# Moving the next graph's first norm, the mask transposes and the folds of gathered rows in an eight-graph GNN kernel

**Profile.** The page is one execution under the profiler, slowest core; times in us unless marked ns, Lnnn a source line. Parts: engine busy times, 40 slices in busy tenths (PEclk is TensorE's granted clock), DMA queues, the critical chain, the costliest instruction groups (busy, mean ns, idle before and its releaser), DMA issues.

```text
span 2848.3 us, 41080 instructions
## 1 busy us (share of the span) xinstructions
PE 2102.0 (74%) x12074; PEld 1038.6 (36%) x12074; DVE 1983.9 (70%) x6081; ACT 1236.1 (43%) x1521; POOL 1579.7 (55%) x1608
## 2 busy tenths in 40 slices
PE   2111576987789876987689876987689876987698
PEld 1100353335423453335423452335423552334323
DVE  8433567876788777876788777877788667735563
ACT  3200332674336632673336532573337522572254
POOL 4777777746677366736676366737676367200000
PEclk9999976997779976998779876998779986997799
DMA  5556447724574345624574345534583247310010
GB/s 167 115 64 50 83 68 105 85 77 87 75 107 85 80 67 96 84 77 81 85 96 91 76 66 97 82 97 62 84 96 94 38 47 102 26 52 1 22 24 8
DMA packets 121935, 213.58 MB, mean 75 GB/s; under 512 B 41508, under 2 KB 67240, under 8 KB 121704
## 3 DMA queue, kind: packets, MB, share of 16 engines
q0 software_dynamic: 51200, 104.96, 33.8%
q1 hardware_dynamic: 61288, 72.35, 8.0%
q10 hardware_dynamic: 9216, 33.56, 3.5%
HBM read 176.75 MB, written 8.39 MB: 65 GB/s over the span
## 4 chain that ended last, share of the span: by engine, by line
PE 56%; DVE 14%; issue 11%; ACT 9%; POOL 7%; DMA 2%; SPq 1%; ACTq 0%; DVEq 0%; POOLq 0%
PE ps L1434 8%; PE ps L1541 8%; POOL rows L435 7%; PE ps L1528 7%; PE ps L1530 7%; PE ps L1504 7%; PE ps L1447 3%; DVE junk L818 3%; ACT U L1120 3%; PE ps L1449 2%; ACT outT L988 2%; PE ps L1490 2%; PE ps L1392 1%; ACT U L1106 1%; DMA U<-ones 1%
## 5 line engine op out<-in xcount | busy, mean ns | idle before, releaser
L435 POOL DMA_INDIRECT rows<-hscr,idx x1600 | 1578.5, 987 | 863.7 <-issue 791.8
L1120 ACT ACTIVATE U<-ps 128x1024 f32<-128x1024 f32 x512 | 521.7, 1024 | 352.9 <-PE ps L1530 345.7
L826 DVE CUSTOM_DVE_ANT_0 junk<-ps,mb 128x512 bf16<-128x512 f32 x768 | 511.2, 691 | 141.9 <-PE ps L1504 136.2
L1528 PE MATMUL ps<-U 99*128 99x512 bf16 x1024 | 396.6, 387 | 17.9 <-ACT U L1106 15.8
L1530 PE MATMUL ps<-mT,identbig 128*128 128x512 fp8e4 x1024 | 394.5, 385 | 0.0
L1504 PE MATMUL ps<-U 96*128 96x512 bf16 x768 | 298.2, 390 | 12.7 <-DVE mxp L826 4.8
L1541 PE MATMUL ps<-U,vaug 128*17 128x512 f32 x2048 | 270.1, 598 | 36.2 <-ACT U L1120 35.6
L1434 PE MATMUL ps<-haug,U 128*128 128x131 f32 x2048 | 274.0, 293 | 0.0
L1434 PEld LDWEIGHTS ps<-haug,U 128*128 128x128 f32 x2048 | 272.7, 207 | 3.4
L753 DVE SCALAR_TENSOR_TENSOR U<-U,dcs,ps 128x1024 f32<-128x1024 f32 x128 | 163.2, 1277 | 132.4 <-PE ps L1449 78.5
L1333 PE MATMUL ps<-ident,agg 128*128 128x128 f32 x64 | 22.0, 344 | 264.4 <-DVE xA L663 170.3
(11 more groups left out here) (182 smaller groups left out, 3045.0 us busy)
## 6 DMA issues: line engine op xcount, KB each, us to landing
adjk<-in_adj SPq DMA_DIRECT2D x64, 512.0 KB
adjm<-in_adj ACTq DMA_DIRECT2D x64, 512.0 KB
rows<-hscr,idx POOLq DMA_INDIRECT x1600
U<-parts SPq DMA_DIRECT2D x768, 32.0 KB
x<-in_x SPq DMA_DIRECT2D x8, 512.0 KB, 5.3
hscr<-hA SPq DMA_DIRECT2D x8, 512.0 KB, 5.6
out_x<-U SPq DMA_DIRECT2D x8, 512.0 KB, 3.6
U<-ones SPq DMA_DIRECT2D x64, 6.0 KB
```

The source lines that it names most:

```text
L435: pool.indirect_dma_start(out=rows[:, t % 2, k * C:(k + 1) * C], out_offset=None, in_=hscr[par][:, :], in_offset=bass.IndirectOffsetOnAxis ...
L826: V.tensor_tensor_reduce(out=junk[:, 0, n * HALF:(n + 1) * HALF], in0=ps[:, MXB + n, :], in1=mb[:, t, n * HALF:(n + 1) * HALF], scale=1.0, ...
L1120: A.activation(PT3[:, n % 2, 2 * m:2 * m + 2, :], ps[:, 2 * m:2 * m + 2, :], ACT.Exp).then_inc(p_ready.sem, 1)
L1528: M(o, stackk[0:KS, h, k * P:(k + 1) * P], stackq[0:KS, h, ih * HALF:(ih + 1) * HALF], start=True, stop=False)
```

**Starting point.**

| what | value |
|---|---|
| median of 3 runs | 2851.29 us (2845.53 to 2852.54) |
| the profiled execution's own time | 2850.19 us |
| its span | 2848.3 us |
| mean granted TensorE clock | 0.863 |
| busy: PE, DVE, ACT, POOL | 74%, 70%, 43%, 55% of the span |
| chain that ended last: PE, DVE, issue, ACT, POOL, DMA | 56%, 14%, 11%, 9%, 7%, 2% |

**Task.**

```python
h = relu(layernorm(x));  x = x + L0(adj, h)   # first 25 neighbours of each row: max of their h rows, then a 256->128 linear, relu
h = relu(layernorm(x));  x = x + L1(h, adj)   # additive attention: softmax over adj of relu(s_i + d_j), times h W, then elu
h = relu(layernorm(x));  x = x + L2(h, adj)   # additive attention with leaky relu (0.2), no elu
h = relu(layernorm(x));  x = x + L3(h, adj)   # 8-head dot-product attention under the mask, output projection
# x: (8, 1024, 128) f32, adj: (8, 1024, 1024) int32
```

**Change tried.** Three things are moved. The next graph's first norm is applied and transposed beside the output projection (into banks 2 and 3), its relu follows the attention's evacuation, and its destination product (`add_rows`) follows the output projection; three of the first four mask transposes go into the next stage. The folds of gathered rows are placed earlier: tile 0 in the last head group of the graph before, tile 1 at logits 1 to 3, tile 2 from logit 4 on, tile 3 where tile 2 was, tile 4 ahead of the Q/K/V products. In both additive layers the column-sum term for empty rows, the first two mask products and the neighbour layer's output product are put ahead of the shift rows. Besides these, the layer norm's application for l = 1 and 2 is split between VectorE (4 tiles) and ScalarE (4 tiles), the elu drops one pass, and the Q/K parts are made by halves with head 0's K part stored by ScalarE's queue. The diff is cut to its core.

```diff
@@ SyncE: load_stacks
                 for h in range(H):
+                    sp.dma_start(stackk[KQ:KS, h, :], ones3[:, :]).then_inc(stacked[h].sem, 16)
+                for h in range(H):
                     for n, (side, part) in enumerate(PART_ORDER):
+                        if h == 0 and side == 1:
+                            continue
...
-                    sp.dma_start(stackk[KQ:KS, h, :], ones3[:, :]).then_inc(stacked[h].sem, 16)
@@ VectorE
+            def apply_low(g, l):
+                dve.wait_ge(ch_lnB.sem, ch_lnB.of(g, (l + 1) * LN_STEPS))
+                dve.wait_ge(hT_full.sem, hT_full.of(g, 2 * l))
+                for t in range(4):
+                    last = V.tensor_scalar(xn[:, t, :], xB[:, t, :], lnB[:, t, 9:10], lnB[:, t, 11:12], ALU.mult, ALU.add)
+                last.then_inc(xn_low.sem, 1)
@@ add_out, l == 0
-                        for t in range(t0, t1):
-                            last = V.tensor_scalar(y[:, t * C:(t + 1) * C], pv[:, t - t0, 0:C], rden[:, t:t + 1],
-                                                   None, ALU.mult)
+                        last = V.tensor_tensor(
+                            y[:, t0 * C:t1 * C].rearrange("p (t c) -> p t c", c=C), pv[:, :, 0:C],
+                            rden[:, t0:t1].rearrange("p (t a) -> p t a", a=1).broadcast_to([P, t1 - t0, C]), ALU.mult)
...
-                    V.tensor_scalar(ym, y, 0.0, None, ALU.min).then_inc(ym_ready.sem, 1)
@@ qkv
+                rest(0, 0, 1)
+                rest(0, 1, 2)
+                rest(1, 0, 3)
+                low(0, 0, 4)
+                rest(1, 1, 5)
+                low(0, 1, 6)
+                low(1, 0, 7)
+                low(1, 1, 8)
@@ stages
-                    elif jt == 1:
-                        beside(finish_rows, 0, 1 - par)
-                    elif jt == 2:
+                    elif jt in (1, 2):
+                        beside(fold_rows, 1, jt - 1)
+                        if jt == 2:
+                            beside(finish_rows, 0, 1 - par)
+                    elif jt == 3:
+                        beside(fold_rows, 1, 2)
                         ahead(scales_A)
-                    elif jt in (3, 4):
-                        beside(fold_rows, 1, jt - 3)
+                    elif jt == 4:
+                        beside(fold_rows, 2, 0)
                     elif jt == 5:
                         ahead(make_key, 0, ABANK)
-                        beside(fold_rows, 1, 2)
+                    elif jt == 6:
+                        beside(fold_rows, 2, 1)
...
-                beside(reduce_rows, 0)
...
+                beside(fold_rows, 2, 2)
...
                 norm_rows_B(g, 1)
-                beside(reduce_rows, 2)
+                apply_low(g, 1)
+                beside(reduce_rows, 3)
                 beside(finish_rows, 1, 1 - par)
                 add_max(g, 1)
...
                 ahead(make_key, 3, ABANK)
-                beside(reduce_rows, 3)
                 add_out(g, 1)
                 norm_rows_B(g, 2)
+                apply_low(g, 2)
+                beside(reduce_rows, 4)
                 beside(finish_rows, 3, 1 - par)
                 qkv(g)
-                beside(reduce_rows, 4)
...
+                ahead(reduce_rows, 0)
                 ahead(make_key, 7, ABANK)
                 beside(norm_rows_B, 0)
-                ahead(lists, 3, par, 0, ROUNDS)
+                ahead(lists, 3, par, 0, ROUNDS + 2)
                 normalise(g)
@@ ScalarE: stages
-                norm_B(g, 0)
-                take_x(g)
-                relu_T(g, 0)
+                mask_T(g, 1)
+                mask_T(g, 2)
                 add_evac(g, 0)
+                mask_T(g, 3)
+                add_rows_evac(g, 0)
...
                 out_copy(g, 3)
+                beside(apply_first, 0)
                 beside(mask_T, 0)
-                beside(mask_T, 1)
+                beside(apply_first, 1)
                 att_evac(g)
-                beside(mask_T, 2)
-                beside(mask_T, 3)
+                beside(relu_T, 0)
@@ TensorE: add_attend
-                    if jt == 0:
-                        pe.wait_ge(cs_ready.sem, cs_ready.of(g, l + 1))
...
                 masks(0)
                 masks(1)
+                pe.wait_ge(cs_ready.sem, cs_ready.of(g, l + 1))
+                empty_sums(0)
+                beside_tile(-1)
+                c_rows(g, l)
                 pe.wait_ge(c3row_ready.sem, c3row_ready.of(g, l + 1))
...
+                    if jt == 1:
+                        empty_sums(1)
+                        empty_sums(2)
...
                 weigh(T - 1)
-                for n, (t0, t1) in enumerate(ADD_TILES):
-                    for t in range(t0, t1):
-                        o = ps[:, OUTB + n, (t - t0) * AW:(t - t0 + 1) * AW]
-                        last = M(o, erow[:, t * P:(t + 1) * P], colsum[:, :], start=False, stop=(t == t1 - 1))
-                    last.then_inc(pv_full.sem, 1)
@@ TensorE: stages
-                trans_x(g, 0)
+                add_rows(g, 0)
+                mask_T(g, 2)
                 add_proj(g, 0)
+                mask_T(g, 3)
+                add_sources(g, 0)
                 add_colsum(g, 0)
...
-                c_rows(g, 0)
-                beside(agg_out, 0)
...
-                project(g, lambda step: beside(mask_T, step))
+                def next_graph(step):
+                    if step == 0:
+                        beside(mask_T, 0)
+                    if step == 2:
+                        beside(trans_x, 0)
+                        beside(mask_T, 1)
+
+                project(g, next_graph)
```

More of the change, by code:

```diff
@@ L260, in build @@
         ch_lnB = count("ch_lnB", 3 * LN_STEPS)
-        xn_ready = count("xn_ready", 3 * 2)
+        xn_ready = count("xn_ready", 4)
+        xn_low = count("xn_low", 2)
         proj_full = count("proj_full", 2)
@@ L282, in build @@
         x_ready = count("x_ready", 2)
-        q_full = count("q_full", 1)
-        k_full = count("k_full", 1)
+        q_full = count("q_full", 2)
+        k_full = count("k_full", 2)
         v_full = count("v_full", 1)
         v_ready = count("v_ready", 1)
-        qk_act = count("qk_act", 4)
-        qk_dve = count("qk_dve", 4)
+        qk_act = count("qk_act", 8)
+        qk_dve = count("qk_dve", 8)
         stacked = [count(f"stacked{h}", 16 * STACK_DMAS) for h in range(H)]
@@ L362, in load_stacks @@
                 for h in range(H):
+                    sp.dma_start(stackk[KQ:KS, h, :], ones3[:, :]).then_inc(stacked[h].sem, 16)
+                for h in range(H):
                     for n, (side, part) in enumerate(PART_ORDER):
+                        if h == 0 and side == 1:
+                            continue
                         if h == 0 and n < 4:
-                            sp.wait_ge(qk_act.sem, qk_act.of(g, n + 1))
+                            sp.wait_ge(qk_act.sem, qk_act.of(g, (2, 5, 6, 8)[n]))
                         elif h == 0:
-                            sp.wait_ge(qk_dve.sem, qk_dve.of(g, n - 1))
-                        stack = (stackq, stackk)[side]
+                            sp.wait_ge(qk_dve.sem, qk_dve.of(g, (6, 8)[n - 4]))
+                        elif h == 1 and n == 1:
+                            sp.wait_ge(qk_act.sem, qk_act.of(g, 8))
+                            sp.wait_ge(qk_dve.sem, qk_dve.of(g, 8))
                         for m, term in enumerate(TERMS):
                             if term[side] == part:
-                                sp.dma_start(stack[m * D:(m + 1) * D, h, :],
+                                sp.dma_start((stackq, stackk)[side][m * D:(m + 1) * D, h, :],
                                              parts[h * D:(h + 1) * D, side, part, :]).then_inc(stacked[h].sem, 16)
-                    sp.dma_start(stackk[KQ:KS, h, :], ones3[:, :]).then_inc(stacked[h].sem, 16)
             def store(g):
@@ L722, in add_max @@
                                            accum_out=dmx[:, t:t + 1]).then_inc(amax_done.sem, 1)
-                add_cols(g, l)
+                    if t == T - 2:
+                        add_cols(g, l)
                 ch = Chain(ch_c, g, CH_C * l + 1)
@@ L792, in qkv, with rest, low @@
             def qkv(g):
[L794 to L797, removed]
+                def rest(side, n, after):
+                    half = slice(n * HALF, (n + 1) * HALF)
+                    dve.wait_ge(qk_act.sem, qk_act.of(g, after))
+                    V.scalar_tensor_tensor(out=qkr[:, side, half], in0=ps[:, 2 - 2 * side + n, :], scalar=bqk[:, side:side + 1],
+                                           in1=parts[:, side, 0, half], op0=ALU.add, op1=ALU.subtract).then_inc(qk_dve.sem, 1)
+                def low(side, n, after):
+                    half = slice(n * HALF, (n + 1) * HALF)
+                    dve.wait_ge(qk_act.sem, qk_act.of(g, after))
+                    V.tensor_tensor(parts[:, side, 2, half], qkr[:, side, half], parts[:, side, 1, half],
```

(131 more changed lines are left out.)

23 lines of the change are left out of this document (11 added, 12 removed).

**Outcome.** The kernel needs nearly the same time, 0.36% less.

The changed kernel takes 2840.48 us (median of 6 runs, 2835.67 to 2850.3) against 2851.36 us before: a ratio of 0.9964, 95% interval 0.9949 to 0.9978. It is faster by 0.36% where 3.4% were forecast.

A forecast was written before the change was run, and what follows sets the result against it. It took a serial chain through TensorE, VectorE and ScalarE as the bound at the graph boundary and additive layers; 2.4 + 3 + 3 + 1 + 4 = 13 us a graph, some 98 us in all, gave 2753 us, range 2715 to 2800.

The forecast's parts named there:

- the wait ahead of layer 1's maxima: Before layer 1's maxima, VectorE would wait about 5 us for tile 3's gather, ahead of that tile's fold.
- layer 0's end: At the end of layer 0, the empty-row sums leave the chain, 1.99 us, a gain swallowed by VectorE's wait.
- empty-row sums: At the end of each additive layer, these sums leave the chain, 1.99 us.
- one graph's gain of 13 us: Over a whole graph, the terms sum to about 13 us, some 98 us over seven to eight graphs.
- the fold ahead of layer 1's output: Ahead of layer 1's output, the fold that held it is moved away, gaining about 3 us.
- The boundary up to the first logit: At the graph boundary, maxima come some 6 us earlier, but the first logit moves only about 2.4 us.
- the split norm: The layer norm's application, split between VectorE and ScalarE, gives about 1 us.
- The shift rows of layer 1: Between layer 1's shift rows and logits, mask products and the neighbour output product leave the path, about 3 us.
- norm and stores: Before the Q/K scores, the split norm gives about 1 us and Q/K stores begun earlier about 4 us.
- The way to the other side that I named: Early folds of tiles 3 and 0 wait 17 us longer every graph, ending about 2880 us; slower overall: 0.06.

**Why the prediction was wrong.**

**The direction was right, the size was not.** 2753 us were forecast and 2840 measured. The main cause is that the change moved folds of gathered rows ahead of their gathers' landing, so that VectorE waited for them on the path: with every fold put back and all else kept the changed kernel took 2765 us, and the fold moves alone made the kernel before 76 us slower (2928 against 2852 us). Two places make up the loss: tile 3's fold in graphs 1 to 6, some 70 us, and the folds of graph 0, some 18 us that a mend of graph 0 alone could return, against the 87 us missing.

**The step that failed: the wait ahead of layer 1's maxima.** I put it at about 5 us and let it be paid by what layer 0's end had gained. It was 13.59 us in the graph that I had read, and layer 1's first maximum came 28.4 us after layer 0's output instead of 19.5 us: nothing was swallowed, 8.9 us a graph were lost. In the six graphs the wait was 10.87 to 13.59 us. Nor did layer 0's end give anything to pay with: from its first logit to its output it took 28.4 us instead of 27.5. The sum was not sound by its own terms either: a wait of 5 us against the 1.99 us of empty-row sums at layer 0's end leaves 3 us that were not taken off, and layer 1's own 1.99 us were not counted. I had the mechanism (tile 3's gather cannot start before tile 1 is folded, and 25 instructions at 0.94 + 0.31 us take 31 us), but not its full length. The gather began 13.7 us after layer 0's first logit (1332.96 after 1319.3), its 25 instructions took 33.3 us with the few longer ones among them, and the fold could start 6.5 us after the last of them had ended (1366.3 to 1372.8). I had counted 31 us for the gather and nothing for the landing; the 2.3 and 6.5 us left out make 8.8 us, which is about what the wait had over 5 us. The Trainium skill ("Perfetto Trace Analysis", the section on the SWDGE DMA instruction, that is, a DMA issued by GpSimd) says that such an instruction's profiled end is when its descriptors (the lists of transfers) are made, not when the data has moved; the trace agrees, with the 6.5 us. With the fold 4.4 us long, the maxima could start 13.7 + 33.3 + 6.5 + 4.4 = 57.9 us after the first logit, which is what was measured (1319.3 to 1377.2); before the change it was 48.7 us (1300.8 to 1349.5).

**What shows it.** With tile 1 folded 6 us before the end of the last residual instead of 28 us after it, and tile 3's fold left in its new place, that wait was gone in graphs 1 to 6 and the kernel took 2771 us, 70 us less than the changed kernel; layer 1's first maximum came 16.7 us after layer 0's output instead of 28.4 us, and six times these 11.7 us are 70 us. In these graphs GpSimd's gathers were thus not a bound in sum; between tile 2's and tile 3's gather GpSimd had stood idle for 30.96 us, waiting, by the code and the times, for the buffer that tile 1's fold frees: that fold ended at 1332.2, and the gather began at 1333.0.

**Graph 0 was not priced.** I multiplied one graph's gain of 13 us by seven to eight. In graph 0 the gathers of the next graph run back to back from the stage's start, and there the folds of tiles 1, 2 and 3 waited 16.47, 19.06 and 8.72 us, 44 us in all against 23 us before: it ended 25.6 us later (666.4 against 640.8 us), not 13 us sooner. Putting only its folds of tiles 1 to 3 back returned 18 us (2822 us), and the graph then ended at 642.8 us, still 2 us later than before the change: there the next fold, tile 4's, waited 8.90 us in its turn.

**The other terms came out in sum, not one by one.** With all folds at their old places, a graph takes 306.0 us instead of 317.3: 11.3 us, where the forecast without the fold moves was 10 (13 less the 3 us for the fold ahead of layer 1's output). The boundary up to the first logit, put at 2.4 us, gave 5.8: the maxima began 3.4 us earlier, and from the last of them to the first logit it took 4.6 us instead of 7.3. In the changed kernel itself the maxima began 7.2 us earlier (6 forecast), the first logit 4.5. The way from layer 0's output to layer 1's maxima, where the split norm acts, gave 3.2 us (19.5 to 16.3; 1 us forecast for the split norm); what of it is the norm was not tried. The shift rows of layer 1 gave 2.6 us (3 forecast); the way to the Q/K scores 3.1 us (norm and stores, 4 to 5 forecast). The empty-row sums, put at 1.99 us at each layer's end, show no gain: from first logit to output both layers took longer with the old fold places, 28.1 against 27.5 us and 31.1 against 29.7; why was not tried. Taking the fold off layer 1's output was worth 3.6 us (27.5 us in the changed kernel, 31.1 with the folds put back; 3 forecast). Graph 7, which has no folds beside it, shows the gain unspoilt: 285.1 instead of 300.2 us. With tile 1 folded sooner and graph 0 as before, the kernel took 2750.6 us. That this is so near the 2753 us forecast is partly luck: a graph gained 15.2 us there (302.1 against 317.3) where 13 were forecast, and graph 0 gained nothing (it ended at 642.9 us).

**The account.** The changed kernel took longer than the same kernel with old fold places, in their profiles: graph 0 26.6 us, graphs 1 to 6 8.1 us each, graph 7 -0.3: 74.9 us, and the medians differ by 75. The way to the other side that I named, the folds of tiles 3 and 0 waiting 17 us longer than thought in every graph, is the one that came, for tile 3 alone and at about half of that (13.59 us where 5 were thought); tile 0's folds did not wait. I gave it too little weight, and the range, which ended at 2800 us, did not allow for it.

**What to carry to other kernels.**

When a consumer is moved earlier, follow its producer back to the event that frees the producer's buffer, and add up start, issue and landing of the transfer to a time that can be set against the consumer's new place; an idle time of the producer's engine just before it (here 30.96 us) says that an earlier consumer is what has to move, not the transfer. Move the folds in the order of the buffers: tile t ahead of tile t+2 by a whole gather and its landing. Read the first and the last trip of a pipeline apart from the middle ones, since their transfers queue in another way.

**What the runs showed of the hardware that I had not expected.**

The rows of an indirect gather could be used only 2.9 to 8.1 us after GpSimd's last instruction of it had ended, in the 15 folds of the changed kernel for which VectorE waited (7.45 us from that instruction's start in the graph told of above). The Trainium skill ("DMA: Bandwidth & Descriptors", the anatomy of one DMA on the SWDGE path) gives a fit of about 2 us and bytes / 436e3 us for one such DMA, which would make some 2.2 us of 64 KB as an estimate; the trace differs, and why it is three times that, here behind 24 others of its kind, was not tried.

The same stretch of TensorE work at the boundary took 4.84 us at a granted clock of 0.99 (nearly all of it at 2.4 GHz) in one graph and 7.72 us at 0.66 (a mix of 1.2 and 2.4 GHz) in another of the same run, in the same order of instructions. In the 10 to 12 us ahead of it TensorE was busy 9.4 us in either graph, at a granted clock of 1.00; what decides which of them a graph gets was not settled.
